# A layer's first keys normalised between two residual additions, with a root of their own

## The chip, the cores and the metric

The kernel runs on one core of a Trainium2 chip (trn2). The metric is the device time of one execution in microseconds (us). The engines are TensorE (PE; PEld is its weight load), VectorE (DVE), ScalarE (ACT), GpSimd (POOL) and SyncE (SP), which issues the DMA transfers.

## The reference

The input is `x`, 8 x 512 x 128 in float32. Two attention blocks with their own side branches come first; the second block's side branch is a stack of six layers, and this stack is most of the program. The change lies in it:

```
for i in range(6):                                  # 8 batches, 512 rows, 128 columns
    x = attn_layer(shift_tokens(x), ...) + x
    x = ffn_layer(shift_tokens(x), ...) + x

attn_layer:                                         # 16 heads of 64
    q, k, v = split(x @ Wqkv)
    q = q / max(norm(q), 1e-12) * qs                # norm per row and head
    k = k / max(norm(k), 1e-12) * ksc
    q = q*cos*scale + rotate_half(q)*sin*scale      # k with 1/scale
    out = local_attention(q, k, v)                  # windows of 32 rows, each with the one before
    return out @ Wo
ffn_layer: layernorm, x @ W1 + b1, a * gelu(gate), @ W2 + b2
```

## The kernel before

**Work and tiles.** The stream `XL` stays in SBUF. Attention takes 128 rows of one batch at a time: 8 batches x 4 tiles = 32 tiles a layer, 192 in all. The FFN takes two batches at a time, `s` = 0 and 1: four pairs a layer. Every engine has its own instruction stream, written by hand, with semaphores between them. The function `tiles` lays out the attention: a `slot` works on three tiles at once, `front` (K, V and Q products, rotation, norms), `mid` (transposes of the normalised K and Q) and `back` (scores, softmax, values, output product). `order` 1 is the slot that has only the layer's first tile, 2 the one with the second, 3 the loop, 4 and 5 the last ones.

**Front, per tile.** TensorE multiplies K (L1471), V (L1481), Q (L1538) into PSUM; the first tile of a layer has code of its own (`first_k` and `first_q` at L1407, V at L1544). ScalarE squares K (L1657) and Q (L1674 or L1690). VectorE multiplies by cosines (L1802) and sines (L1807), adds up the squares (L1812), clamps them (L1861) and makes a first guess of 1/sqrt by integer arithmetic on the bits (L1863). Three Newton steps refine it: y = y * (1.5 - 0.5 * x * y * y). In the tiles from the second on GpSimd does this in 13 small steps of 128x32, K and Q together (L1336 to L1341); in a layer's first tile VectorE does it itself, in 9 steps (L1879 to L1881). GpSimd adds the two halves of the rotation and scales: K at L1324 and L1344, Q at L1347 and L1349. TensorE then transposes K (L1515) and Q (L1551).

**PSUM.** The first tile's Q product lies in banks 6 and 7, which K's transposes use too. So in `order` 2 TensorE waits for more than K's normal form:

```
pe.wait_ge(s_nk, nm)
if order == 2:
    pe.wait_ge(s_aq, nm)
    pe.wait_ge(s_bq, nm)
```

Its V product lies in banks 4 and 5; bank 4 also holds the FFN output of `s` = 1 until VectorE has added it to the stream. So L1544 stands behind `pe.wait_ge(s_xl[1], (l + 1) * PAIRS)`.

**The joint between two layers.** In the last FFN pair TensorE does W2 for `s` = 0 (L1612), then the next layer's first K (L1407), W2 for `s` = 1, and the first Q (L1407). VectorE adds the FFN output to the stream at L1914, once for each `s`, gives SyncE leave to load the next FFN weights (L1922), and goes round its loop to the next layer's first slot. SyncE issues those four loads, and then the windows of V (`ls_vb`, L1268 to L1271) tile by tile as V arrives in SBUF (L1682).

Of the kernel before, what the change touches and what calls it, by code (L numbers as in the profile page):

```python
# [11 lines left out]
ALU = mybir.AluOpType  # L12
ACT = mybir.ActivationFunctionType
AX = mybir.AxisListType

P = 128
# [68 lines left out]
def program(nc, x, consts, wqkv0, wproj0, wff0, rows0, wqkv1, wo1, wqkv, wo, qkscale, w1, w2, cols, b2, out):  # L85
    with ExitStack() as outer:
# [1056 lines left out]
        with ExitStack() as ctx:  # L1143
# [41 lines left out]
            s_fr = sem("rsqrt_steps_first_tile")  # L1185
# [9 lines left out]
            NP = 13  # L1195
            NF = 8 + NRS
            TILES = B * NT
            block = phase(ctx)
# [101 lines left out]
            def _(pool):  # L1300
# [8 lines left out]
                pool.memset(nw[:, 0, :], -0.5).then_inc(s_zero, 1)  # L1309
                pool.memset(nw[:, 1, :], 1.5).then_inc(s_zero, 1)  # L1310
                pool.wait_ge(s_zero, 7)
                v4 = lambda z: z[:, :].rearrange("p (a h e) -> p a h e", a=2, h=H)

                def whole(l, last):
                    def slot(front, mid, back, order):
                        if front:
                            b, t, n = front
                            n, q = l * TILES + n + 1, t % 2
                            y, h, u = rn[:, q, :], nw[:, 2, :], nw[:, 3, :]
                            scale = lambda a: rn[:, q, a * H:a * H + H].unsqueeze(2).to_broadcast([P, H, DH])  # L1320
                            a4, b4 = v4(A[q]), v4(SW)
                            pool.wait_ge(s_ak, n)
                            pool.wait_ge(s_bk, n)
# [419 lines left out]
            def _(dve):  # L1743
                for s in range(2):
                    dve.wait_ge(s_xl[s], PAIRS)
                    dve.wait_ge(f_xt[s], 1)
                dve.wait_ge(s_res, 1)

                def whole(l, last):
                    v4 = lambda z: z[:, :].rearrange("p (a h e) -> p a h e", a=2, h=H)  # L1750
# [40 lines left out]
                    def slot(front, mid, back, order):  # L1791
# [5 lines left out]
                            n = l * TILES + n + 1  # L1797

                        def cosines(a, at, done):
                            src = banks(at, 2).rearrange("p (h e) -> p h e", e=DH)  # L1800
                            tab = TC[:, ft, a, :].unsqueeze(1).to_broadcast([P, H, DH])
                            nc.vector.tensor_tensor(v4(A[fq])[:, a], src, tab, ALU.mult).then_inc(done, 1)  # L1802

                        def sines(a, at, done):
                            src = banks(at, 2).rearrange("p (h e) -> p h e", e=DH)
                            for lo, hi in ((0, h2), (h2, 0)):
                                ins = nc.vector.tensor_tensor(v4(SW)[:, a, :, lo:lo + h2], src[:, :, hi:hi + h2],  # L1807
                                                              TS[:, ft, a, lo:lo + h2].unsqueeze(1).to_broadcast([P, H, h2]), ALU.mult)
                            ins.then_inc(done, 1)

                        def norms(a, done):
                            nc.vector.tensor_reduce(ss[:, fq, a * H:a * H + H], v4(SQ)[:, a], AX.X, ALU.add).then_inc(done, 1)  # L1812

                        if back:
                            for a in range(2):
# [4 lines left out]
                                dve.wait_ge(s_mx, 2 * n - 1 + a)  # L1820
                                nc.vector.tensor_tensor(PR[:, a * T:a * T + T].rearrange("p (i n) -> p i n", n=2 * WIN), so,
                                                        top.unsqueeze(2).to_broadcast([P, H // 2, 2 * WIN]), ALU.subtract).then_inc(s_sub, 1)
                        if front:
                            dve.wait_ge(s_tab, l + 1)
                            dve.wait_ge(s_sqk, nf)
                            cosines(1, K_BANK if order > 1 else K_EARLY, s_ak)
                            if order > 1:
                                dve.wait_ge(s_ck, nf - 1)
                            sines(1, K_BANK if order > 1 else K_EARLY, s_bk)
                        def residual(b, t, n):  # L1830
                            dve.wait_ge(s_w, n)
                            row = XL[:, b, t + 1, :]
# [19 lines left out]
                            nc.vector.tensor_tensor(y2[:, :, H // 2 - 1], last[:, :, 0:DH], r2[:, :, H // 2 - 1].unsqueeze(2).to_broadcast([P, 2, DH]),  # L1852
                                                    ALU.mult).then_inc(s_y, 1)
                        if front:
                            norms(1, s_rdk)
# [7 lines left out]
                            nc.vector.tensor_scalar(rn[:, fq, :].bitcast(I32), norm.bitcast(I32), -0.5, float(0x5F3759DF),  # L1863
                                                    ALU.mult, ALU.add).then_inc(s_rs, 1)
                            if order == 1:
                                dve.wait_ge(s_rs, 2 * nf)
                                y, u = rn[:, fq, :], rf[:, :]
                                done = [0]

                                def rlink(ins):  # L1870
                                    done[0] += 1
                                    if done[0] == 9:
                                        ins.then_inc(s_nw, NP)
                                    else:
                                        ins.then_inc(s_fr, 1)
                                        dve.wait_ge(s_fr, l * 8 + done[0])

                                for _ in range(3):
                                    rlink(nc.vector.tensor_tensor(u, y, y, ALU.mult))  # L1879
                                    rlink(nc.vector.scalar_tensor_tensor(out=u, in0=u, scalar=-0.5, in1=norm, op0=ALU.mult, op1=ALU.mult))  # L1880
                                    rlink(nc.vector.scalar_tensor_tensor(out=y, in0=u, scalar=1.5, in1=y, op0=ALU.add, op1=ALU.mult))  # L1881
# [12 lines left out]
                    def layer(p, more):  # L1894
# [67 lines left out]
```

## Time and profile before

| | |
|---|---|
| median of 3 runs | 4308.8 us (4302.24 to 4313.85) |
| profiled execution | 4308.45 us, of which the span from first to last instruction is 4306.6 us |
| TensorE busy | 4052.7 us, 94% |
| VectorE busy | 3353.2 us, 78% |
| GpSimd busy | 2620.8 us, 61% |
| ScalarE busy | 2358.7 us, 55% |
| mean granted TensorE clock | 0.983 of full speed |

The six layers begin at about 885 us of the span and take some 567 us each, of which the FFN with its four pairs is 75 to 85 us. Busy shares are means over all of it; what counts for a change in one place is which wait ends last there.

### The profile page before, as it was taken

To read this page: it belongs to the slowest core of one execution; us is meant where nothing else is said; L and a number is where in the kernel's file an instruction comes from. 1 tells how busy PE (TensorE), PEld (TensorE's weight loads), DVE (VectorE), ACT (ScalarE), POOL (GpSimd) and SP (SyncE) were. 2 spreads that over 40 slices of the span, in tenths; PEclk is the share of its full clock that TensorE was granted. 3 is DMA by queue.
4 is the path that set the end of the run, shared out by engine and by line. 5 is a ranking of instruction groups with operands and counts; after the bars stand their busy time and mean duration, and the time that the engine had idled before them with its cause. 6 is when DMAs were issued, how large, how long until landed. Compare 5 with 4: busy or idle time off the path is not lost. (4 is left out here: it accounts for less than half of the span.)

```text
span 4306.6 us, 164017 instructions
## 1 busy us (share of the span) xinstructions
PE 4052.7 (94%) x68417; PEld 2645.7 (61%) x68417; DVE 3353.2 (78%) x5648; ACT 2358.7 (55%) x3366; POOL 2620.8 (61%) x3609
## 2 busy tenths in 40 slices
PE   4988999989999999999999999999999999999998
PEld 2554333357776577765776666767667676667665
DVE  7786888868787778886888777887778877777786
ACT  3654777745555455554555545555445555455553
POOL 5552111157875477773878737787457875477772
PEclk9998999999999999999999999999999999999999
DMA  2323111123332133321333213333123322133330
GB/s 76 86 80 79 53 53 59 51 63 78 78 83 66 50 78 80 82 65 47 80 83 78 75 32 87 81 77 78 51 64 83 77 78 72 39 76 81 80 77 21
DMA packets 216795, 298.57 MB, mean 69 GB/s; under 512 B 44241, under 2 KB 110801, under 8 KB 215377
## 3 DMA queue, kind: packets, MB, share of 16 engines
q1 hardware_dynamic: 216144, 288.46, 25.4%
q8 instruction: 583, 9.55, 0.9%
q14 instruction: 68, 0.55, 0.0%
HBM read 58.13 MB, written 14.68 MB: 17 GB/s over the span
## 5 line engine op out<-in xcount | busy, mean ns | idle before, releaser
L1657 ACT ACTIVATE ls_r<-PS 128x1024 f32<-128x1024 f32 x192 | 196.7, 1024 | 741.0 <-PE PS L1471 714.7
L1802 DVE TENSOR_TENSOR ls_a<-PS,TC 128x1024 f32<-128x1024 f32 x384 | 467.8, 1220 | 66.2 <-ACT ls_r L1657 63.6
L1812 DVE TENSOR_REDUCE ls_ss<-ls_r 128x16 f32<-128x1024 f32 x384 | 465.9, 1215 | 64.1 <-ACT ls_r L1690 64.1
L1324 POOL TENSOR_TENSOR ls_a<-ls_a,ls_q 128x1024 f32<-128x1024 f32 x192 | 453.8, 2364 | 97.0 <-DVE ls_q L1807 97.0
L1807 DVE TENSOR_TENSOR ls_q<-PS,TS 128x512 f32<-128x512 f32 x768 | 491.6, 682 | 0.0
L1347 POOL TENSOR_TENSOR ls_a<-ls_a,ls_q 128x1024 f32<-128x1024 f32 x192 | 457.0, 2380 | 2.6 <-DVE ls_a L1802 2.6
L1571 PE MATMUL PS<-WO,ls_r 128*128 128x128 f32 x3072 | 400.3, 284 | 0.5 <-ACT ls_r L1700 0.5
L1690 ACT ACTIVATE ls_r<-PS 128x1024 f32<-128x1024 f32 x186 | 190.9, 1026 | 375.6 <-PE PS L1538 375.6
L1344 POOL TENSOR_TENSOR ls_a<-ls_a,ls_rn 128x1024 f32<-128x1024 f32 x192 | 365.3, 1903 | 29.2 <-DVE ls_rn L1881 14.6
L1538 PE MATMUL PS<-WQ,ls_xsT 128*128 128x512 f32 x744 | 380.2, 635 | 0.0
L1571 PEld LDWEIGHTS PS<-WO,ls_r 128*128 128x128 f32 x3072 | 364.6, 195 | 18.2 <-ACT ls_r L1700 1.9
L1349 POOL TENSOR_TENSOR ls_a<-ls_a,ls_rn 128x1024 f32<-128x1024 f32 x192 | 365.6, 1904 | 15.0
L1471 PE MATMUL PS<-WQ,ls_xsT 128*128 128x512 f32 x744 | 367.3, 616 | 2.2 <-DVE XL L1833 1.4
L1481 PE MATMUL PS<-WQ,ls_xsT 128*128 128x512 f32 x744 | 349.6, 592 | 0.0
L1067 DVE TENSOR_REDUCE mxs<-PS 128x2 f32<-128x1024 f32 x256 | 306.0, 1221 | 46.4 <-PE PS L921 44.1
L1002 ACT ACTIVATE PT<-PS 128x512 f32<-128x512 f32 x512 | 282.0, 599 | 108.9 <-PE PS L930 102.7
L1531 PE MATMUL PS<-ls_vb,ls_q 64*32 64x65 f32 x24576 | 286.6, 226 | 34.1 <-issue 28.0
L1455 PE MATMUL PS<-ls_kT,ls_qT 64*32 64x64 f32 x24576 | 318.0, 225 | 0.0
L1819 DVE TENSOR_REDUCE ls_mx<-PS 128x8 f32<-128x512 f32 x384 | 263.4, 686 | 65.2 <-PE PS L1455 60.9
L1455 PEld LDWEIGHTS PS<-ls_kT,ls_qT 64*32 64x32 f32 x24576 | 280.3, 105 | 50.0 <-issue 43.4
L1848 DVE RECIPROCAL ls_rc<-PS 128x14 f32<-128x14 f32 x192 | 47.2, 246 | 335.5 <-PE PS L1531 335.5
L1531 PEld LDWEIGHTS PS<-ls_vb,ls_q 64*32 64x32 f32 x24576 | 259.7, 105 | 72.2 <-issue 71.9
(271 smaller groups left out, 8489.2 us busy)
## 6 DMA issues: line engine op xcount, KB each, us to landing
ls_vb<-ls_vt SPq DMA_DIRECT2D x1152, 130.0 KB
ls_vb<-ls_vt SPq DMA_DIRECT2D x672, 65.0 KB
QT<-scratch SPq DMA_DIRECT2D x576, 32.0 KB
KT<-scratch SPq DMA_DIRECT2D x576, 32.0 KB
scratch<-WQ SPq DMA_DIRECT2D x96, 128.0 KB, 1.9
ls_xs<-XL SPq DMA_DIRECT2D x42, 256.0 KB, 3.2
WQ<-wqkv SPq DMA_DIRECT2D x6, 1536.0 KB, 6.4
ls_vb<-ls_vz SPq DMA_DIRECT2D x96, 65.0 KB
```

Source lines behind the costliest of these rows:

```text
L1324: pool.tensor_tensor(a4[:, 1], a4[:, 1], b4[:, 1], ALU.add).then_inc(s_ck, 1)
L1344: pool.tensor_tensor(a4[:, 1], a4[:, 1], scale(1), ALU.mult).then_inc(s_nk, 1)
L1347: pool.tensor_tensor(a4[:, 0], a4[:, 0], b4[:, 0], ALU.add).then_inc(s_cq, 1)
L1349: pool.tensor_tensor(a4[:, 0], a4[:, 0], scale(0), ALU.mult).then_inc(s_nq, 1)
L1455: ins = pe.matmul(banks(S_BANK[a])[WIN * w:WIN * w + WIN, i * 2 * WIN:(i + 1) * 2 * WIN], qT[r, i, WIN * w:WIN * w + WIN], kT[r, i, k0:k0 ...
L1471: ins = pe.matmul(banks(K_BANK + c), rows, WQ[:, INNER + c * 512:INNER + c * 512 + 512], start=True, stop=True)
L1531: ins = pe.matmul(o[WIN * w:WIN * w + WIN, at:at + DH + 1], PRT[r, i * P + WIN * w:i * P + WIN * w + WIN], VB[q][r, w, i, :], start=True, ...
L1538: ins = pe.matmul(banks(Q_BANK + c), rows, WQ[:, c * 512:c * 512 + 512], start=True, stop=True)
L1571: ins = pe.matmul(banks(W_BANK)[:, 0:D], YT[:, i * P:i * P + P], WO[:, i, :], start=(i == 0), stop=(i == INNER // P - 1))
L1802: nc.vector.tensor_tensor(v4(A[fq])[:, a], src, tab, ALU.mult).then_inc(done, 1)
L1807: ins = nc.vector.tensor_tensor(v4(SW)[:, a, :, lo:lo + h2], src[:, :, hi:hi + h2], TS[:, ft, a, lo:lo + h2].unsqueeze(1).to_broadcast([P, ...
L1812: nc.vector.tensor_reduce(ss[:, fq, a * H:a * H + H], v4(SQ)[:, a], AX.X, ALU.add).then_inc(done, 1)
```

## The change

**1.** A new function `first_keys(l)` does the K part of a layer's first tile on VectorE: cosines, sines, the norm, and the whole root of K, 16 columns wide, with a semaphore of its own (`k_roots_first_tile`). It is called once before the first layer, and for each later layer between the two residual additions of the last FFN pair. The first slot then does only Q: norm and a second root, 16 columns wide. **2.** The clamp multiplies by -0.5 as well, so the norms hold -x/2; the bit guess has another constant to match, and GpSimd's 13 steps become 12. **3.** In the first tile GpSimd waits for K's root ahead of K's scaling, and for Q's root only ahead of Q's scaling.

```diff
@@ GpSimd, per tile
-                            y, h, u = rn[:, q, :], nw[:, 2, :], nw[:, 3, :]
+                            y, h, u = rn[:, q, :], ss[:, q, :], nw[:, 3, :]
...
                             if order == 1:
-                                pool.wait_ge(s_nw, n * NP)
+                                pool.wait_ge(s_kf, l + 1)
                             else:
                                 pool.wait_ge(s_rs, 2 * n)
-                                link(pool.tensor_tensor(h, ss[:, q, :], nw[:, 0, :], ALU.mult))
                                 for _ in range(3):
...
                             pool.tensor_tensor(a4[:, 0], a4[:, 0], b4[:, 0], ALU.add).then_inc(s_cq, 1)
+                            if order == 1:
+                                pool.wait_ge(s_nw, n * NP)
@@ VectorE, new
+                def halved(x):
+                    return nc.vector.tensor_scalar(x, x, 1e-24, -0.5, ALU.max, ALU.mult)
...
+                def first_keys(l):
+                    nf = l * TILES + 1
+                    dve.wait_ge(s_tab, l + 1)
+                    dve.wait_ge(s_sqk, nf)
+                    cosines_of(0, 1, K_EARLY, s_ak)
+                    sines_of(0, 1, K_EARLY, s_bk)
+                    norms_of(0, 1, s_rdk)
+                    dve.wait_ge(s_rdk, nf)
+                    x, y, u = ss[:, 0, H:2 * H], rn[:, 0, H:2 * H], rf[:, H:2 * H]
+                    halved(x).then_inc(s_fr, 1)
+                    dve.wait_ge(s_fr, l * 18 + 1)
+                    guessed(y, x).then_inc(s_fr, 1)
+                    dve.wait_ge(s_fr, l * 18 + 2)
+                    refined(l, y, x, u, 2, s_kf, 1)
+
+                first_keys(0)
@@ VectorE, first slot
-                        if front:
+                        if front and order > 1:
                             dve.wait_ge(s_tab, l + 1)
                             dve.wait_ge(s_sqk, nf)
...
-                            norm = ss[:, fq, :]
-                            nc.vector.tensor_scalar(norm, norm, 1e-24, None, ALU.max).then_inc(s_rs, 1)
+                            cols_ = slice(0, 2 * H if order > 1 else H)
+                            x, y = ss[:, fq, cols_], rn[:, fq, cols_]
+                            halved(x).then_inc(s_rs, 1)
...
+                                refined(l, y, x, rf[:, 0:H], 10, s_nw, NP)
@@ VectorE, residual additions of an FFN pair
                                                     R[s][:, T:2 * T].rearrange("p (t d) -> p t d", t=NT), ALU.add).then_inc(s_xl[s], 1)
+                            if not more and not last and s == 0:
+                                first_keys(l + 1)
```

How the change moves VectorE's instructions at the joint: before, the two residual additions stand together (`XL<-PS,ls_r`), and behind the loop's branch come K's cosines (`ls_a`), its sines (`ls_q`), both norms (`ls_ss`) and one root of 32 columns (`ls_rn`, `ls_rf`):

```order
L1914 TENSOR_TENSOR XL<-PS,ls_r 128x512 [waits a0_rows_summed,a0_rows_centred]
L1914 TENSOR_TENSOR XL<-PS,ls_r 128x512 [waits a0_rows_squared,a0_weights_loaded]
L1922 MEMSET ls_mx 128x1
L1924 REGISTER_ALU
L1924 COMPARE_AND_BRANCH
L1802 TENSOR_TENSOR ls_a<-PS,TC 128x1024 [waits k_squares,tables]
L1807 TENSOR_TENSOR ls_q<-PS,TS 128x16x32 x2
L1812 TENSOR_REDUCE ls_ss<-ls_r 128x16
L1812 TENSOR_REDUCE ls_ss<-ls_r 128x16 [waits q_squares]
L1861 TENSOR_SCALAR ls_ss<-ls_ss 128x32 [waits q_norms,k_norms]
L1863 TENSOR_SCALAR ls_rn<-ls_ss 128x32 [waits rsqrt_first]
L1879 TENSOR_TENSOR ls_rf<-ls_rn 128x32 [waits rsqrt_first]
```

After the change the K part, of which the first seven instructions are shown, stands between the additions; the rest of its chain, eight more steps, follows in the place of the dots, and Q's norm and root follow the branch:

```order
L1952 TENSOR_TENSOR XL<-PS,ls_r 128x512 [waits a0_rows_squared,a0_weights_loaded]
L1754 TENSOR_TENSOR ls_a<-PS,TC 128x1024 [waits k_squares]
L1759 TENSOR_TENSOR ls_q<-PS,TS 128x16x32 x2
L1764 TENSOR_REDUCE ls_ss<-ls_r 128x16
L1767 TENSOR_SCALAR ls_ss<-ls_ss 128x16 [waits k_norms]
L1770 TENSOR_SCALAR ls_rn<-ls_ss 128x16 [waits rsqrt_steps_first_tile]
L1778 TENSOR_TENSOR ls_rf<-ls_rn 128x16 [waits rsqrt_steps_first_tile]
...
L1952 TENSOR_TENSOR XL<-PS,ls_r 128x512 [waits a0_rows_centred,a0_qkv_weights_loaded]
L1962 MEMSET ls_mx 128x1
L1964 COMPARE_AND_BRANCH
L1764 TENSOR_REDUCE ls_ss<-ls_r 128x16 [waits q_squares]
L1767 TENSOR_SCALAR ls_ss<-ls_ss 128x16 [waits q_norms,k_norms]
```

So the second addition moves behind 15 instructions, and Q's norm and root no longer share theirs with K. (A semaphore that is used again is shown under its first name: those in the rows of the additions are the FFN's.)

GpSimd's root of a tile (`ls_nw`, `ls_rn`) before, from its first step to the end of the first of three rounds:

```order
L1324 TENSOR_TENSOR ls_a<-ls_a,ls_q 128x1024 [waits k_sin,k_cos]
L1336 TENSOR_TENSOR ls_nw<-ls_ss,ls_nw 128x32 [waits rsqrt_first]
L1338 TENSOR_TENSOR ls_nw<-ls_rn 128x32 [waits rsqrt_steps]
L1339 TENSOR_TENSOR ls_nw<-ls_nw 128x32 [waits rsqrt_steps]
L1340 TENSOR_TENSOR ls_nw<-ls_nw 128x32 [waits rsqrt_steps]
L1341 TENSOR_TENSOR ls_rn<-ls_rn,ls_nw 128x32 [waits rsqrt_steps]
```

and after:

```order
L1323 TENSOR_TENSOR ls_a<-ls_a,ls_q 128x1024 [waits k_sin,k_cos]
L1336 TENSOR_TENSOR ls_nw<-ls_rn 128x32 [waits rsqrt_first]
L1337 TENSOR_TENSOR ls_nw<-ls_nw,ls_ss 128x32 [waits rsqrt_steps]
L1338 TENSOR_TENSOR ls_nw<-ls_nw 128x32 [waits rsqrt_steps]
L1339 TENSOR_TENSOR ls_rn<-ls_rn,ls_nw 128x32 [waits rsqrt_steps]
```

The first step, which multiplied the norms by -0.5, is gone; the second step of a round now reads the norms themselves.

## Rows read from the trace of the kernel before

**Rows 1.** The page, engines: busy us (share of the span), instructions.

```profile
PE 4052.7 (94%) x68417; PEld 2645.7 (61%) x68417; DVE 3353.2 (78%) x5648; ACT 2358.7 (55%) x3366; POOL 2620.8 (61%) x3609
```

**Rows 2.** Waits of TensorE, 950 to 1360 us: us in total, times, longest.

```profile
PE PS L1531 <- issue: 2.8, 8, 0.9
PE PS L1506 <- ACT ls_q L1662: 0.7, 1, 0.7
```

**Rows 3.** Waits of TensorE over the whole span.

```profile
PE PS L1515 <- DVE ls_a L1802: 18.6, 6, 3.5
...
PE PS L1551 <- POOL ls_a L1349: 8.6, 7, 1.7
```

**Rows 4.** Time line, fifth joint, VectorE: start us, us, what [idle before <- releaser].

```profile
3723.25 0.69 DVE L1914 TENSOR_TENSOR XL<-PS,ls_r 128x512 f32<-128x512 f32 x1 [3.71 <-PE PS L1612]
...
3723.87 1.22 DVE L1802 TENSOR_TENSOR ls_a<-PS,TC 128x1024 f32<-128x1024 f32 x1
...
3726.20 2.33 DVE L1812 TENSOR_REDUCE ls_ss<-ls_r 128x16 f32<-128x1024 f32 x2
...
3728.64 0.18 DVE L1861 TENSOR_SCALAR ls_ss<-ls_ss 128x32 f32<-128x32 f32 x1
...
3731.06 1.28 DVE L1807 TENSOR_TENSOR ls_q<-PS,TS 128x512 f32<-128x512 f32 x2
```

**Rows 5.** Time line, fifth joint, the other engines.

```profile
3720.51 1.02 ACT L1657 ACTIVATE ls_r<-PS 128x1024 f32<-128x1024 f32 x1 [5.78 <-PE PS L1407]
...
3724.70 1.88 PE L1544 MATMUL PS<-WQ,ls_xsT 128*128 128x512 f32 x4
...
3733.58 1.94 PE L1515 MATMUL PS<-CT,ls_a 128*128 128x128 f32 x8 [3.48 <-DVE ls_a L1802]
...
3736.00 1.90 POOL L1349 TENSOR_TENSOR ls_a<-ls_a,ls_rn 128x1024 f32<-128x1024 f32 x1
...
3738.05 1.07 PE L1551 MATMUL PS<-CT,ls_a 128*128 128x128 f32 x8
```

**Rows 6.** Groups by line: count, then busy us, mean ns of one, and idle before.

```profile
L1812 DVE TENSOR_REDUCE ls_ss<-ls_r 128x16 f32<-128x1024 f32 x384 | 465.9, 1215 | 64.1 <-ACT ls_r L1690 64.1
...
L113 DVE TENSOR_TENSOR ls_fs<-ls_fs 128x8 f32<-128x8 f32 x72 | 12.0, 167 | 2.5
```

**Rows 7.** Line 1879 alone: ns minimum/median/maximum, first and last start.

```profile
L1879 DVE TENSOR_TENSOR ls_rf<-ls_rn x18: 191/192/193, 895.0 to 3730.4; 128x32 f32<-128x32 f32 x18
```

**Rows 8.** Time line, start of the first layer.

```profile
888.71 1.02 ACT L1657 ACTIVATE ls_r<-PS 128x1024 f32<-128x1024 f32 x1 [2.57 <-PE PS L1407]
...
889.76 1.23 DVE L1802 TENSOR_TENSOR ls_a<-PS,TC 128x1024 f32<-128x1024 f32 x1 [9.91 <-ACT ls_r L1657]
...
896.98 1.28 DVE L1807 TENSOR_TENSOR ls_q<-PS,TS 128x512 f32<-128x512 f32 x2
```

**Rows 9.** Time line, last tile of the last layer's attention.

```profile
4192.95 0.26 POOL L1336 TENSOR_TENSOR ls_nw<-ls_ss,ls_nw 128x32 f32<-128x32 f32 x1 [1.66 <-DVE ls_rn L1863]
...
4197.22 1.90 POOL L1344 TENSOR_TENSOR ls_a<-ls_a,ls_rn 128x1024 f32<-128x1024 f32 x1
...
4203.63 1.06 PE L1551 MATMUL PS<-CT,ls_a 128*128 128x128 f32 x8 [1.73 <-POOL ls_a L1349]
...
4207.58 0.69 DVE L1819 TENSOR_REDUCE ls_mx<-PS 128x8 f32<-128x512 f32 x1 [0.93 <-PE PS L1455]
```

**Rows 10.** Stretch of the fifth joint: length, busy us of each engine, PEclk, DMA.

```profile
3733.50:3735.30 1.80, 1.72 (x8) 1.75 (x9) 1.80 (x3) 0.00 (x0) 1.74 (x1) 0.50 0.78 205
```

**Rows 11.** Time line, first joint, V product, V windows and third V copy.

```profile
1455.06 1.98 PE L1544 MATMUL PS<-WQ,ls_xsT 128*128 128x512 f32 x4 [0.38 <-issue]
...
1468.98 3.03 SPq L1271 DMA_DIRECT2D ls_vb<-ls_vt  x3
...
1477.74 1.02 ACT L1682 ACTIVATE ls_vt<-PS 128x1024 f32<-128x1024 f32 x1
```

**Rows 12.** DMA issues by line: count, KB each, median us to landing.

```profile
scratch<-WQ SPq DMA_DIRECT2D x96, 128.0 KB, 1.9
```

More of the change, by code:

```diff
@@ L1184, in program @@
             s_rdk, s_rdq, s_rs, s_nw = sem("k_norms"), sem("q_norms"), sem("rsqrt_first"), sem("rsqrt_steps")
-            s_fr = sem("rsqrt_steps_first_tile")
+            s_fr, s_kf = sem("rsqrt_steps_first_tile"), sem("k_roots_first_tile")
             s_ck, s_cq, s_nk, s_nq = sem("k_rotated"), sem("q_rotated"), sem("k_normal"), sem("q_normal")
@@ L1194, in program @@
             f_ch = sem("f_chain")
-            NP = 13
+            NP = 12
             NF = 8 + NRS
@@ L1308, in _ @@
                 pool.memset(kT[:, :, 0:WIN], 0.0).then_inc(s_zero, 1)
-                pool.memset(nw[:, 0, :], -0.5).then_inc(s_zero, 1)
                 pool.memset(nw[:, 1, :], 1.5).then_inc(s_zero, 1)
-                pool.wait_ge(s_zero, 7)
+                pool.wait_ge(s_zero, 6)
                 v4 = lambda z: z[:, :].rearrange("p (a h e) -> p a h e", a=2, h=H)
@@ L1747, in _, with cosines_of, sines_of @@
                 dve.wait_ge(s_res, 1)
+                v4 = lambda z: z[:, :].rearrange("p (a h e) -> p a h e", a=2, h=H)
+                h2 = DH // 2
+                def cosines_of(ft, a, at, done):
+                    src = banks(at, 2).rearrange("p (h e) -> p h e", e=DH)
+                    tab = TC[:, ft, a, :].unsqueeze(1).to_broadcast([P, H, DH])
+                    nc.vector.tensor_tensor(v4(A[ft % 2])[:, a], src, tab, ALU.mult).then_inc(done, 1)
+                def sines_of(ft, a, at, done):
+                    src = banks(at, 2).rearrange("p (h e) -> p h e", e=DH)
+                    for lo, hi in ((0, h2), (h2, 0)):
+                        ins = nc.vector.tensor_tensor(v4(SW)[:, a, :, lo:lo + h2], src[:, :, hi:hi + h2],
+                                                      TS[:, ft, a, lo:lo + h2].unsqueeze(1).to_broadcast([P, H, h2]), ALU.mult)
+                    ins.then_inc(done, 1)
@@ new lines, in norms_of, with guessed @@
+                def norms_of(fq, a, done):
+                    nc.vector.tensor_reduce(ss[:, fq, a * H:a * H + H], v4(SQ)[:, a], AX.X, ALU.add).then_inc(done, 1)
+                def halved(x):
+                    return nc.vector.tensor_scalar(x, x, 1e-24, -0.5, ALU.max, ALU.mult)
+                def guessed(y, x):
+                    return nc.vector.tensor_scalar(y.bitcast(I32), x.bitcast(I32), -0.5, float(0x5F3759DF - 2 ** 30 - 2 ** 22),
+                                                   ALU.mult, ALU.add)
@@ new lines, in refined @@
+                def refined(l, y, x, u, before, sem_, count):
+                    ops = []
+                    for i in range(3):
+                        for j in range(3):
+                            if j == 0:
+                                ins = nc.vector.tensor_tensor(u, y, y, ALU.mult)
+                            elif j == 1:
+                                ins = nc.vector.tensor_tensor(u, u, x, ALU.mult)
+                            else:
+                                ins = nc.vector.scalar_tensor_tensor(out=y, in0=u, scalar=1.5, in1=y, op0=ALU.add, op1=ALU.mult)
+                            if (i, j) == (2, 2):
+                                ins.then_inc(sem_, count)
+                            else:
+                                ins.then_inc(s_fr, 1)
+                                before += 1
+                                dve.wait_ge(s_fr, l * 18 + before)
@@ L1799, in cosines @@
                         def cosines(a, at, done):
-                            src = banks(at, 2).rearrange("p (h e) -> p h e", e=DH)
-                            tab = TC[:, ft, a, :].unsqueeze(1).to_broadcast([P, H, DH])
-                            nc.vector.tensor_tensor(v4(A[fq])[:, a], src, tab, ALU.mult).then_inc(done, 1)
+                            cosines_of(ft, a, at, done)
                         def sines(a, at, done):
[L1805 to L1809, printed above, removed]
+                            sines_of(ft, a, at, done)
                         def norms(a, done):
-                            nc.vector.tensor_reduce(ss[:, fq, a * H:a * H + H], v4(SQ)[:, a], AX.X, ALU.add).then_inc(done, 1)
+                            norms_of(fq, a, done)
                         if back:
@@ L1822, in slot @@
                                                         top.unsqueeze(2).to_broadcast([P, H // 2, 2 * WIN]), ALU.subtract).then_inc(s_sub, 1)
-                        if front:
+                        if front and order > 1:
                             dve.wait_ge(s_tab, l + 1)
                             dve.wait_ge(s_sqk, nf)
[L1826 to L1829, printed above, removed]
+                            cosines(1, K_BANK, s_ak)
+                            dve.wait_ge(s_ck, nf - 1)
+                            sines(1, K_BANK, s_bk)
                         def residual(b, t, n):
@@ L1854, in slot @@
                         if front:
-                            norms(1, s_rdk)
+                            if order > 1:
+                                norms(1, s_rdk)
                             dve.wait_ge(s_sqq, nf)
@@ L1859, in slot @@
                             dve.wait_ge(s_rdq, nf)
-                            norm = ss[:, fq, :]
-                            nc.vector.tensor_scalar(norm, norm, 1e-24, None, ALU.max).then_inc(s_rs, 1)
+                            cols_ = slice(0, 2 * H if order > 1 else H)
+                            x, y = ss[:, fq, cols_], rn[:, fq, cols_]
+                            halved(x).then_inc(s_rs, 1)
                             dve.wait_ge(s_rs, 2 * nf - 1)
-                            nc.vector.tensor_scalar(rn[:, fq, :].bitcast(I32), norm.bitcast(I32), -0.5, float(0x5F3759DF),
-                                                    ALU.mult, ALU.add).then_inc(s_rs, 1)
+                            guessed(y, x).then_inc(s_rs, 1)
                             if order == 1:
                                 dve.wait_ge(s_rs, 2 * nf)
[L1867 to L1881, printed above, removed]
+                                refined(l, y, x, rf[:, 0:H], 10, s_nw, NP)
                             if order > 1:
```

## The prediction

> **What bounds the kernel now.** I read the page first: TensorE is busy for 94% of the span [rows 1]. Busy time alone does not say that it is the limit, so I then read TensorE's waits over 410 us in the middle of the first attention loop: 3.5 us in all, none of them on GpSimd or VectorE roots [rows 2]. Inside the loop the matmuls follow each other, and nothing that GpSimd does earlier can show. Over the whole span, however, TensorE does wait on the two engines that the change touches: 18.6 us, six times, for VectorE's Q cosines, and 8.6 us, seven times, for GpSimd's scaled Q [rows 3]. The six are the first tile of each of the six layers; six of the seven are the last tile of each layer's attention. Only these twelve places can pay or cost. At a layer's end I then read the time line, where a wait stands in brackets: VectorE idles 3.71 us between the two residual additions, then does the new layer's K and Q work in one stretch, and TensorE stands still for 3.48 us until the Q cosines are there (K's transposes go to the banks in which the early Q lies) [rows 4, 5].
>
> **The change, part by part.** *What the root costs alone.* From the clamp L1861 to Q's sines L1807 the 11-instruction chain takes 3731.06 - 3728.64 = 2.42 us at 32 columns [rows 4]. The change makes two such chains, each 16 wide. No row shows 16 columns. A 128x8 step takes 167 ns [rows 6] and a 128x32 one 192 ns [rows 7], so about 1 ns a column; 16 columns should save 0.016 us a step, and a chain takes 2.42 - 11 x 0.016 = 2.24 us. Bounds: 2.16 us (every step at the 8-wide price) and 2.42 us (no saving). So splitting the root nearly doubles it.
>
> Against that stands the Trainium skill, "VectorE: DVE Perf Modes", section on the TRN2 errata: an instruction that reads SBUF pays a fixed latency whatever its size. By that alone a chain would stay at 2.42 us and the sum below would end about 2 us higher; the rows show a small saving beside a large fixed part, and go before it.
>
> *The first layer* has no residual additions to hide in; `first_keys(0)` simply stands ahead of the Q work. Before, K cosines to Q sines took 896.98 - 889.76 = 7.22 us [rows 8]. Now they take K's cosines and sines, 3726.20 - 3723.87 = 2.33; then twice a norm of 1.22 [rows 6], 0.11 until its clamp (3728.64 less the end of the norm pair, 3728.53) and a chain of 2.24: 2.33 + 2 x 3.57 = 9.47 us [rows 4]. **+2.25 us**, all on the path, because K's transposes wait for Q's cosines and not for K's normal form.
>
> *The five joints between layers.* The K cosines can start when ScalarE has squared K, at 3720.51 + 1.02 = 3721.53 [rows 5], plus 0.03 for the hand-over (889.76 against 889.73 in rows 8): 2.31 us earlier than 3723.87. From there to Q's sines the new order needs 9.47 us and the second residual addition, 0.62 (3723.87 - 3723.25) [rows 4]; before it was 3731.06 - 3723.87 = 7.19. Net 9.47 + 0.62 - 7.19 - 2.31 = +0.59 us. The gap is filled, but with more new work than it holds. Behind Q's cosines everything is a chain: GpSimd's add and scaling, then Q's transposes L1551, 4.47 us after K's transposes L1515 [rows 5]; of the other four joints three read 4.46 to 4.48 and one 5.14. So **5 x 0.59 = +2.95 us**.
>
> What is queued behind: the second residual addition waits until K's root is through, 3721.56 + 2.33 + 3.57 = 3727.46 instead of 3723.25. The V product L1544 waits for it (its banks hold that FFN output), and starts at 3728.2 instead of 3724.70, 3.5 us late; behind it on TensorE stand the next K and V products. The three took 5.40 us (from 3724.70 to 3.48 us ahead of 3733.58 [rows 5]) and would end at 3733.6, just before K's transposes are free to go at 3734.17. I cost this lateness at nothing: the cover is TensorE's former idle time, and it is used up. SyncE's weight loads and the first V windows come later too (rivals 2 and 3).
>
> *K's normal form in A* comes earlier on GpSimd, but the transposes wait for the Q banks: nothing.
>
> *One step fewer on GpSimd.* The factor -0.5 moves into VectorE's clamp, which keeps its instruction count. On GpSimd 13 steps take 4197.22 - 4192.95 = 4.27 us, 0.33 each [rows 9]. In 180 of 186 tiles this buys nothing [rows 2]. In a layer's last tile GpSimd runs from the root to the scaled Q without a gap, TensorE waits 1.73 us for it, and VectorE behind that waits 0.93 us for the scores [rows 9]: the 0.33 passes through. **6 x 0.33 = -1.97 us**.
>
> *Sum:* +2.25 + 2.95 - 1.97 = +3.2 us on the profiled execution's 4308.45 us: **4311.7 us**. That execution lies 0.35 us below the median of the three runs, so the forecast is 0.07% above the median. With the chain's bounds, 12 chains by -0.08 to +0.18 us, the sum is +2.3 to +5.4.
>
> **The rivals.** *1. The narrow chain is cheap, and the joint gains.* Were a step's price proportional to its width, a chain would take 1.21 us: K cosines to Q sines 7.41 us, so +0.2 at the start and 7.41 + 0.62 - 7.19 - 2.31 = -1.47 at each joint, with the last tiles -9.1 us: 4299 us. For it: the 2.31 us of idle time are real. Against: 167 ns at a quarter of the width [rows 6, 7]. It decides below 1.95 us a chain. Chance 0.09.
>
> *2. The clock (slower).* After its idle time TensorE ran K's transposes at a granted clock of 0.50, the 1.2 GHz level [rows 10]: eight in 1.94 us [rows 5]. Now the idle time lies ahead of the three products (from about 3724.7, where the V product used to follow the early Q product, to 3728.2). If they run at the lower level as long as the transposes and the product behind them did, about 1.7 us are lost; they end at 3735.3, V's copy takes 1.1, the Q product 1.98 [rows 11], and that ends at 3738.4, still before the scaled Q at 3738.64. So it decides beyond about 1.9 us. Wholly at 1.2 GHz they would take 10.8 us, and L1551 would come at 3742.1, +3.4 us a joint: +17, 4329 us. The Trainium skill, "TensorE: Matmul & The Clock Gate", section on HAM oscillation, says the same of waits ahead of matmuls: the array starts throttled each time. Chance 0.13, most of it short of the whole price.
>
> *3. The V windows come late.* At the first joint SyncE issued the last window of the second tile by 1472.01, and ScalarE's third V copy, which waits for them, ran at 1477.74 [rows 11]: 5.73 us. The windows move by 3.5 us (5.1 with a slow V product), the copy by 0.59, which leaves 1.2 to 2.8 us for landing. Another 128 KB transfer lands in 1.9 us [rows 12]. Up to 1.5 us at four joints (the last joint has more room): +6, 4318 us. Chance 0.12.
>
> *4. The change does nothing measurable:* the start is partly hidden and the joint even. 4307 us, as -1.97 stays. Chance 0.08. *5.* The tile loop is bound by GpSimd after all: 186 x 0.33 = -61 us, 4250 us; rows 2 speak against it. Chance 0.02.
>
> **How the numbers follow.** Forecast 0.56; rivals 0.09, 0.13, 0.12, 0.08, 0.02. The three runs of before lie 11.6 us apart, about 0.3%, which is also what one can tell from no change: 12.9 us. The likeliest case with this spread is 4304 to 4319; reaching towards rivals 1, 2 and 3, the range is **4301 to 4322**. Slower by over 0.3% means above 4321.7, which only the dearer half of rival 2, or 2 and 3 together, reach: 0.10. Faster means below 4295.9: rival 5 and little of rival 1: 0.05. Within: 0.85.
>
> **What would show it.** At the joints: VectorE busy from the K squares to the second residual, that addition some 4 us later after the first one, K's 16-wide chain at 2.2 to 2.4 us, V products 3 us late, Q's cosines 0.6 us later against the first residual. In layer 1: K's transposes 2.2 us later after K's cosines. At the end of attention: TensorE's wait for GpSimd down from 1.7 to 1.4 us. The forecast is wrong if a chain takes under 1.95 us, if the products after the new idle time lose over 1.9 us, if the third V copy waits, or if the tile loop itself changes its pace.

## The result, and the profile after

The changed kernel takes 4325.77 us (median of 6 runs, 4322.02 to 4329.0) against 4310.36 us for the kernel before (6 runs, 4302.24 to 4313.85): a ratio of 1.0034, 95% interval 1.0024 to 1.0045. It is slower, and by five times the forecast of +3.2 us. The profiled execution took 4322.02 us, 13.6 us more than that of before.

The page of the profile after, engines: busy us (share of the span), instructions.

```profile
PE 4052.5 (94%) x68417; PEld 2646.0 (61%) x68417; DVE 3376.1 (78%) x5714; ACT 2359.1 (55%) x3366; POOL 2569.1 (59%) x3422
```

Against [rows 1] TensorE works as long as before, GpSimd 51.7 us less, and **VectorE 22.9 us more**. Its 66 new instructions (a root of 11 for six layers) explain at most 66 x 0.175 = 11.6 us of that. The groups by line of the changed kernel (count, then busy us, mean ns of one, and idle before) show most of the rest:

```profile
L1767 DVE TENSOR_SCALAR ls_ss<-ls_ss 128x32 f32<-128x32 f32 x186 | 33.8, 182 | 19.7
...
L1767 DVE TENSOR_SCALAR ls_ss<-ls_ss 128x16 f32<-128x16 f32 x12 | 8.4, 700 | 0.8
L1778 DVE TENSOR_TENSOR ls_rf<-ls_rn 128x16 f32<-128x16 f32 x36 | 8.3, 231 | 1.2
```

The clamp L1767 takes 182 ns at 32 columns and 700 ns at 16, and L1778, elsewhere 0.17 us, 231. An instruction that gets dearer with half the work is not working all that time. The time line of the first joint says what it does; VectorE first (start us, us, what [idle before <- releaser]):

```profile
1457.81 1.22 DVE L1754 TENSOR_TENSOR ls_a<-PS,TC 128x1024 f32<-128x1024 f32 x1 [2.01 <-ACT ls_r L1657]
...
1460.15 1.21 DVE L1764 TENSOR_REDUCE ls_ss<-ls_r 128x16 f32<-128x1024 f32 x1
1461.39 1.36 DVE L1767 TENSOR_SCALAR ls_ss<-ls_ss 128x16 f32<-128x16 f32 x1
...
1469.00 1.28 DVE L1759 TENSOR_TENSOR ls_q<-PS,TS 128x512 f32<-128x512 f32 x2
```

GpSimd in the same stretch:

```profile
1460.38 2.34 POOL L1323 TENSOR_TENSOR ls_a<-ls_a,ls_q 128x1024 f32<-128x1024 f32 x1 [15.05 <-DVE ls_q L1759]
1464.92 1.90 POOL L1342 TENSOR_TENSOR ls_a<-ls_a,ls_rn 128x1024 f32<-128x1024 f32 x1 [2.20 <-DVE ls_rn L1782]
```

GpSimd's add of K's rotation runs from 1460.38 to 1462.72. The clamp begins beside it and ends at 1462.75: it has stood still, and its 1.36 us are 0.17 of work and 1.19 of waiting. The norm L1764 beside the same add took its usual 1.21 us. So in this kernel one kind of VectorE instruction is held by a GpSimd instruction over SBUF and another is not. The start of layer 1 shows it twice, VectorE and GpSimd:

```profile
888.67 1.23 DVE L1754 TENSOR_TENSOR ls_a<-PS,TC 128x1024 f32<-128x1024 f32 x1 [9.54 <-ACT ls_r L1657]
...
892.25 1.37 DVE L1767 TENSOR_SCALAR ls_ss<-ls_ss 128x16 f32<-128x16 f32 x1
...
897.19 0.54 DVE L1767 TENSOR_SCALAR ls_ss<-ls_ss 128x16 f32<-128x16 f32 x1
...
899.81 1.28 DVE L1759 TENSOR_TENSOR ls_q<-PS,TS 128x512 f32<-128x512 f32 x2
```

```profile
891.24 2.35 POOL L1323 TENSOR_TENSOR ls_a<-ls_a,ls_q 128x1024 f32<-128x1024 f32 x1 [9.48 <-DVE ls_q L1759]
895.80 1.90 POOL L1342 TENSOR_TENSOR ls_a<-ls_a,ls_rn 128x1024 f32<-128x1024 f32 x1 [2.21 <-DVE ls_rn L1782]
```

K's clamp ends with the add, Q's clamp with the scaling of K (895.80 + 1.90 = 897.70). At the last joint the add comes 2.5 us late, 8.04 us behind the layer's first K product and not 5.54 (why stayed open; some kernels below show it there, some not), and a two-input step of the chain is caught instead, GpSimd and VectorE:

```profile
3739.18 2.37 POOL L1323 TENSOR_TENSOR ls_a<-ls_a,ls_q 128x1024 f32<-128x1024 f32 x1 [17.54 <-issue]
```

```profile
3737.70 0.17 DVE L1767 TENSOR_SCALAR ls_ss<-ls_ss 128x16 f32<-128x16 f32 x1
...
3739.37 2.20 DVE L1778 TENSOR_TENSOR ls_rf<-ls_rn 128x16 f32<-128x16 f32 x1
```

The Trainium skill, "SBUF — State Buffer", section "Who interferes with whom", states this as a rule: VectorE and GpSimd share one pair of SBUF ports under an exclusive lock; a VectorE instruction in a two-port mode (a `tensor_scalar` can enter one) or with two SBUF inputs and a GpSimd instruction that reads SBUF shut each other out, and whichever started first keeps the ports until it ends; a `tensor_reduce` never contends here. The trace agrees: the clamp 1.36 for 0.17 us, the two-input step 2.20 for 0.17, the norm 1.21 beside the add as without it. The other order stands in the trace of the kernel before, far from the change: an add of GpSimd (L735, 1.26 us at its shortest) that began at 43.26 us, 0.02 us behind a two-input VectorE step of 0.69 us (L591), took 1.80 us.

**The sum.** I take the time from a layer's first K product (L1407) to Q's first transposes (L1551). TensorE before and after at the first joint:

```profile
1448.40 1.88 PE L1407 MATMUL PS<-WQ,ls_xsT 128*128 128x512 f32 x4
...
1467.99 0.74 PE L1551 MATMUL PS<-CT,ls_a 128*128 128x128 f32 x5
```

```profile
1454.84 1.88 PE L1407 MATMUL PS<-WQ,ls_xsT 128*128 128x512 f32 x4
...
1465.50 2.98 PE L1544 MATMUL PS<-WQ,ls_xsT 128*128 128x512 f32 x4 [4.38 <-DVE XL L1952]
...
1472.45 1.04 PE L1515 MATMUL PS<-CT,ls_a 128*128 128x128 f32 x8
...
1476.04 1.06 PE L1551 MATMUL PS<-CT,ls_a 128*128 128x128 f32 x8 [0.33 <-POOL ls_a L1349]
```

That is 19.59 us before and 21.20 after. All six places, in us, with the four kernels below that matter most:

| kernel | layer 1 | joint 1 | 2 | 3 | 4 | 5 |
|---|---|---|---|---|---|---|
| before | 19.08 | 19.59 | 19.59 | 19.58 | 20.25 | 19.46 |
| changed | 23.32 | 21.20 | 21.19 | 21.19 | 21.23 | 22.01 |
| norm_twice | 23.31 | 21.33 | 21.20 | 21.20 | 21.19 | 23.73 |
| two_norms | 22.95 | 22.12 | 22.32 | 21.95 | 22.33 | 23.45 |
| two_norms_late_scale | 21.56 | 20.67 | 20.01 | 19.99 | 19.99 | 20.59 |
| rotation_only | 19.17 | 18.19 | 18.18 | 18.18 | 18.19 | 18.10 |

Changed less before: 4.24 + 1.61 + 1.60 + 1.61 + 0.98 + 2.55 = +12.6 us. The ends of attention give back 2.1 us (the time from TensorE's first products on the stream for the FFN, L1397, to the output product L1571 of the layer's last tile but one fell by 0.25 to 0.44 us each; to the end of the last tile's output product the six differences scatter from -1.1 to +0.8 us and sum to -1.7), where GpSimd's twelve steps now take 4210.21 - 4206.28 = 3.93 us against 4.27 in [rows 9], and TensorE waits 1.12 us against 1.73. GpSimd and TensorE there:

```profile
4206.28 0.24 POOL L1336 TENSOR_TENSOR ls_nw<-ls_rn 128x32 f32<-128x32 f32 x1 [2.12 <-DVE ls_rn L1770]
...
4210.21 1.90 POOL L1342 TENSOR_TENSOR ls_a<-ls_a,ls_rn 128x1024 f32<-128x1024 f32 x1
```

```profile
4216.61 1.06 PE L1551 MATMUL PS<-CT,ls_a 128*128 128x128 f32 x8 [1.12 <-POOL ls_a L1349]
```

Together +10.5 us. The remaining 3.1 us between the two profiled executions lie spread over the loops of the layers, whose lengths differ by up to 4 us a layer from profile to profile in both directions; I assign them to nothing.

### The profile page after: what moved, and what is told of

It reads as the page before. It is cut to its first block and busy times, and to the rows that moved or that the text cites. A ratio compares the mean times of both kernels' runs of the same rounds, so it can differ in the third digit from the quotient of the medians.

```text
span 4320.2 us, 163785 instructions
## 1 busy us (share of the span) xinstructions
PE 4052.5 (94%) x68417; PEld 2646.0 (61%) x68417; DVE 3376.1 (78%) x5714; ACT 2359.1 (55%) x3366; POOL 2569.1 (59%) x3422
## 5 line engine op out<-in xcount | busy, mean ns | idle before, releaser
L1764 DVE TENSOR_REDUCE ls_ss<-ls_r 128x16 f32<-128x1024 f32 x384 | 466.3, 1214 | 58.7 <-ACT ls_r L1690 58.5
L1336 POOL TENSOR_TENSOR ls_nw<-ls_rn 128x32 f32<-128x32 f32 x558 | 133.2, 239 | 473.6 <-DVE ls_rn L1770 444.5
L1571 PE MATMUL PS<-WO,ls_r 128*128 128x128 f32 x3072 | 400.9, 285 | 0.5 <-ACT ls_r L1700 0.5
L1342 POOL TENSOR_TENSOR ls_a<-ls_a,ls_rn 128x1024 f32<-128x1024 f32 x192 | 365.1, 1902 | 26.1 <-DVE ls_rn L1782 11.6
L1571 PEld LDWEIGHTS PS<-WO,ls_r 128*128 128x128 f32 x3072 | 365.3, 195 | 18.3 <-ACT ls_r L1700 1.9
```

The source lines that it names most:

```text
L1571: ins = pe.matmul(banks(W_BANK)[:, 0:D], YT[:, i * P:i * P + P], WO[:, i, :], start=(i == 0), stop=(i == INNER // P - 1))
```

## The experiments

My theory after the result: the excess is the port lock. One norm between sines and clamp (1.24 us) no longer covers GpSimd's add (2.34 us), as the two norms of before did (2.33 us, [rows 4]). Rivals: the second chain itself is dear; or the late V product and its clock (the prediction's rival 2). Each ratio below is to runs of the kernel before that were made beside that run. Their medians were 4312.62 us for short_root, residual_first, add_behind_roots and rotation_only, 4316.6 for norm_twice, split_add and two_norms, and 4317.09 for two_norms_late_scale, so the ratios can be compared with the changed kernel's 1.0034, and the times less well.

**short_root.** The kernel before with only the step taken from GpSimd's root; VectorE's clamp multiplies by -0.5:

```
-    link(pool.tensor_tensor(h, ss[:, q, :], nw[:, 0, :], ALU.mult))
+    (y, h, u = rn[:, q, :], ss[:, q, :], nw[:, 3, :]; clamp: ALU.max, then ALU.mult by -0.5)
```

> The kernel before with only GpSimd's root one step shorter (12 steps, the factor -0.5 in VectorE's clamp); keys and the joint stay as before. If the ends of attention are the only places that it touches: six times -0.33 us, 2 us less than before, within what can be told from no change. If the shorter root upsets the pace of the tile loop, which would explain the part of the change's +15 us that its start and joints do not show: about 5 us more than before.

Measured: 4314.37 us, ratio 1.0000 (0.9991 to 1.0009). The trace has some 2 us at the ends of attention, up to the same product, but the interval is 8 us wide, so that the time does not show them. The step is not what made the change slower.

**residual_first.** The changed kernel with the second residual addition between K's sines and K's norm:

```
     sines_of(0, 1, K_EARLY, s_bk)
+    between()                      # at a joint: the residual addition of s = 1
     norms_of(0, 1, s_rdk)
```

> The changed kernel with the second residual addition between K's sines and K's norm. Theory held (a small VectorE instruction from SBUF to SBUF does not end while GpSimd's 128x1024 add or scaling runs): K's clamp at the first four joints falls from 1.36 us to about 0.74, because it starts 0.62 later under the same add, and Q's clamp, which now has no addition ahead of it, meets K's scaling and rises from 0.17 to about 0.8; K cosines to Q sines stays near 11.2 us and the time near that of the changed kernel. Rival (the first step of the narrow chain is slow by itself): K's clamp stays at 1.36, Q's at 0.17. Either way V's product comes some 4 us earlier and TensorE's idle time ahead of it goes.

Measured: 4324.05 us, ratio 1.0025 (1.0015 to 1.0035). At the first joint, VectorE, GpSimd and TensorE:

```profile
1463.64 0.77 DVE L1767 TENSOR_SCALAR ls_ss<-ls_ss 128x16 f32<-128x16 f32 x1
```

```profile
1462.03 2.35 POOL L1323 TENSOR_TENSOR ls_a<-ls_a,ls_q 128x1024 f32<-128x1024 f32 x1 [15.04 <-DVE ls_q L1759]
```

```profile
1473.11 1.94 PE L1515 MATMUL PS<-CT,ls_a 128*128 128x128 f32 x8 [4.55 <-DVE ls_a L1754]
```

The clamp's wait shrinks by the 0.6 us of the addition before it, and still ends with the add (1464.38 and 1464.41). Q's clamp was expected to rise to 0.8 us and took 0.23: it came later than forecast, when K's scaling was nearly through. The V product (at 1463.15, in 1.98 us) is early and no longer slow, but the first four joints take 21.6 to 21.8 us, not less: TensorE now idles 4.55 us ahead of K's transposes, which run eight in 1.94 us, as in [rows 5]. So the late V product was not the cause. It even spared something here: with TensorE idle right ahead of them, the transposes and the Q product behind them (3.62 us, 1.98 in the changed kernel) run slow, and Q's transposes start 0.76 us behind the scaled Q instead of 0.15.

**add_behind_roots.** The changed kernel, where GpSimd starts the first K's add only when both roots are done:

```
+    if order == 1:
+        pool.wait_ge(s_nw, n * NP)
     ...
     pool.tensor_tensor(a4[:, 1], a4[:, 1], b4[:, 1], ALU.add).then_inc(s_ck, 1)
```

> The changed kernel, but in a layer's first tile GpSimd starts K's add only when both of VectorE's roots are through, so that none of its large instructions runs beside them. Theory held: every clamp and step takes 0.17 to 0.18 us, K cosines to Q sines falls from 11.2 to 10.0 us at the joints and from 11.1 to 9.4 at the start; K's scaling then ends late and takes back more than that (scaled Q 18.7 us after K's cosines against 18.3): about 2 us more than the changed kernel. Rival (the first step is slow by itself): the 1.36 us stays, and scaled Q comes 1.2 us later still, some 8 us more than the changed kernel.

Measured: 4331.32 us, ratio 1.0037 (1.0023 to 1.0052). VectorE and TensorE at the first joint:

```profile
1457.38 1.23 DVE L1754 TENSOR_TENSOR ls_a<-PS,TC 128x1024 f32<-128x1024 f32 x1 [2.01 <-ACT ls_r L1657]
...
1460.96 0.17 DVE L1767 TENSOR_SCALAR ls_ss<-ls_ss 128x16 f32<-128x16 f32 x1
...
1463.15 0.68 DVE L1952 TENSOR_TENSOR XL<-PS,ls_r 128x512 f32<-128x512 f32 x1
...
1467.39 1.28 DVE L1759 TENSOR_TENSOR ls_q<-PS,TS 128x512 f32<-128x512 f32 x2
```

```profile
1472.01 1.23 PE L1515 MATMUL PS<-CT,ls_a 128*128 128x128 f32 x8 [2.71 <-POOL ls_a L1344]
```

Without GpSimd beside it the clamp takes 0.17 us, a chain 1463.15 - 1460.96 = 2.19, and from K's cosines to Q's sines it is 10.01 us: the prediction's 9.47 + 0.62 = 10.09. But the add and the scaling of K are late now, K's transposes wait 2.71 us for them, and the joint takes 21.99 us, 0.8 more than in the changed kernel where 0.4 was expected. It is the clamp's 0.17 us, and not the time of these four runs, that speaks against the rival. The work that collides is needed there.

**rotation_only.** Of the change only K's cosines and sines between the additions, and the shorter root; norms and one joint root of 32 columns stay in the slot, where before had them:

```
     cosines_of(0, 1, K_EARLY, s_ak)
     sines_of(0, 1, K_EARLY, s_bk)
-    (K's norm and root)
```

> The kernel before with GpSimd's shorter root, and between the residual additions only K's cosines and sines; both norms and one root of 32 columns stay together behind the loop. Theory held: two norms cover GpSimd's add again, the clamp takes 0.18 us; K cosines start 2.3 us earlier, the residual costs 0.6, and Q's norm then waits for Q's squares: Q's sines 1.4 us earlier than before at each joint, scaled Q too: 5 x -1.4 and 6 x -0.33, -9 us against before, 4301 us, ratio 0.998. If the joint is not bounded by VectorE's chain: only the -2.

Measured: 4301.04 us (4293.65 to 4305.48), ratio 0.9974 (0.9964 to 0.9984): faster than both kernels. VectorE and GpSimd at the first joint:

```profile
1453.19 1.23 DVE L1752 TENSOR_TENSOR ls_a<-PS,TC 128x1024 f32<-128x1024 f32 x1 [2.01 <-ACT ls_r L1655]
...
1458.99 0.18 DVE L1765 TENSOR_SCALAR ls_ss<-ls_ss 128x32 f32<-128x32 f32 x1
...
1461.41 1.28 DVE L1757 TENSOR_TENSOR ls_q<-PS,TS 128x512 f32<-128x512 f32 x2
```

```profile
1455.75 2.35 POOL L1323 TENSOR_TENSOR ls_a<-ls_a,ls_q 128x1024 f32<-128x1024 f32 x1 [15.05 <-DVE ls_q L1757]
```

The add ends at 1458.10, ahead of the clamp: a residual addition and two norms cover it. That the clamp is 32 columns wide does not protect it: in the second tile of this kernel it begins at 1469.13, beside the next add (1468.21, 2.35 us), and takes 1.47 us. The joint takes 18.19 us, 1.40 less than before. The five joints make -7.6 us and the ends of attention some -2; the medians differ by -11.6. Moving the rotation was the good part of the change; TensorE's next wait there is for GpSimd's scaled Q, 1.69 us.

**norm_twice.** The changed kernel plus work that has no use, as long as the missing cover:

```
+    nc.vector.tensor_reduce(rf[:, H:2 * H], v4(SQ)[:, 1], AX.X, ALU.add)
     norms_of(0, 1, s_rdk)
```

> The changed kernel with K's norm of the first tile taken twice (the first into a scratch that the root overwrites), so that 1.21 us of extra VectorE work stands between K's sines and K's clamp; the output is unchanged. Theory (the clamp is held only by GpSimd's K add beside it): the extra norm fills the time that the clamp now stands still, the clamp takes 0.17 to 0.3 us instead of 1.36 at the start of layer 1 and at the first four joints, and from K's first product to Q's transposes nothing changes by over 0.25 us (23.3 us at the start, 21.2 at the joints); the time stays at that of the changed kernel, 4326 us, ratio to before 1.0025 to 1.0045. Rival (a 128x16 root is dear by itself, or K's clamp waits for something on VectorE): the norm adds its 1.21 us six times, joints of 22.4 us, 4333 us, ratio 1.0050.

Measured: 4327.53 us, ratio 1.0029 (1.0018 to 1.0039), with the changed kernel inside the interval. VectorE and GpSimd at the first joint:

```profile
1459.01 1.21 DVE L1796 TENSOR_REDUCE ls_rf<-ls_r 128x16 f32<-128x1024 f32 x1
1460.13 1.21 DVE L1764 TENSOR_REDUCE ls_ss<-ls_r 128x16 f32<-128x1024 f32 x1
1461.37 0.24 DVE L1767 TENSOR_SCALAR ls_ss<-ls_ss 128x16 f32<-128x16 f32 x1
```

```profile
1459.23 2.35 POOL L1323 TENSOR_TENSOR ls_a<-ls_a,ls_q 128x1024 f32<-128x1024 f32 x1 [15.05 <-DVE ls_q L1759]
```

1.2 us more work on VectorE, and layer 1 and the first four joints are the same within 0.13 us. The added norm fits into the time in which the clamp had stood still. (At the last joint, where the add came late again, the extra norm is not free: 23.73 against 22.01 us.)

**split_add.** The changed kernel with GpSimd's add of a layer's first K in two halves:

```
+    pool.tensor_tensor(a4[:, 1, 0:H // 2], a4[:, 1, 0:H // 2], b4[:, 1, 0:H // 2], ALU.add)
+    pool.tensor_tensor(a4[:, 1, H // 2:], a4[:, 1, H // 2:], b4[:, 1, H // 2:], ALU.add).then_inc(s_ck, 1)
```

> The changed kernel with GpSimd's add of the first tile's K in two halves of 128x512 (about 1.17 us each). Theory (a small VectorE instruction waits for the end of the GpSimd instruction that is under way): the clamp gets in at the end of the first half, so it takes about 0.3 us instead of 1.36, and a later step of the same root is held behind the second half, up to 1.2 us; the place as a whole is unchanged within 0.3 us. Rival (both engines share the memory, and the clamp is slowed as long as any add runs): the clamp still takes 1.3 us or more and no later step stalls.

Measured: 4322.11 us, a single run. GpSimd and VectorE at the first joint:

```profile
1460.70 1.26 POOL L1324 TENSOR_TENSOR ls_a<-ls_a,ls_q 128x512 f32<-128x512 f32 x1 [15.04 <-DVE ls_q L1763]
1461.92 1.26 POOL L1325 TENSOR_TENSOR ls_a<-ls_a,ls_q 128x512 f32<-128x512 f32 x1
```

```profile
1461.71 0.28 DVE L1771 TENSOR_SCALAR ls_ss<-ls_ss 128x16 f32<-128x16 f32 x1
1462.03 1.19 DVE L1774 TENSOR_SCALAR ls_rn<-ls_ss 128x16 int32<-128x16 int32 x1
```

The clamp gets in when the first half ends (0.28 us, not 1.36), and the next instruction is held until the second half ends. It is a lock by instruction, not a share of bandwidth: cutting the neighbour moves the wait from one step to the next, and the sum stays (the joint takes 21.18 us).

**two_norms.** Rotation between the additions, then both norms, K's root, Q's root. This was to show what the split root costs without a collision:

```
     norms(0, s_rdq)
+    if order == 1:
+        key_root(l)
```

> The changed kernel with only K's cosines and sines between the two residual additions; then both norms, K's root, Q's root. This keeps the split root and takes away what stood beside GpSimd's K add. Theory (moving the rotation is worth 1.4 us a joint, splitting the root costs one narrow chain, the collision the rest): all clamps 0.17 to 0.2 us; 2.0 us more than the kernel with the joined root at each place (two chains of 2.2 and 2.26 us for one of 2.42): 20.2 us at the joints, 21.2 us at the start; time 4313 us, up to 4318, ratio to before 1.000 to 1.002. Rival (the split itself is what costs, collision or not): 21.2 us at the joints and 23.3 at the start as in the changed kernel, 4325 us, ratio 1.0035.

Measured: 4327.38 us, ratio 1.0026 (1.0016 to 1.0037), 22.0 to 22.3 us at the first four joints: my forecast of 20.2 missed, and so did the rival's 21.2. GpSimd and VectorE at the first joint:

```profile
1463.99 1.90 POOL L1342 TENSOR_TENSOR ls_a<-ls_a,ls_rn 128x1024 f32<-128x1024 f32 x1 [3.03 <-DVE ls_rn L1782]
```

```profile
1464.03 1.89 DVE L1770 TENSOR_SCALAR ls_rn<-ls_ss 128x16 int32<-128x16 int32 x1
```

K's clamp is free now (0.17 us; at the last joint, where the add came late, it is held again), but K's finished root lets GpSimd scale K beside Q's root, and Q's second step waits 1.72 us for it. I had overlooked that the split itself makes a neighbour for the second root.

**two_norms_late_scale.** The same, with that neighbour put behind Q's root:

```
-    pool.wait_ge(s_kf, l + 1)
+    pool.wait_ge(s_nw, n * NP)
     ...
     pool.tensor_tensor(a4[:, 1], a4[:, 1], scale(1), ALU.mult)
```

> As two_norms, but GpSimd scales the first tile's K by its root only when Q's root is done too, so that no GpSimd work over the shared memory stands beside either root. Theory (the excess of two_norms over its forecast was the second step of Q's root, 1.89 us, held until GpSimd's scaling of K, 1.90 us, ended): every step of both roots takes 0.17 to 0.2 us, from K's first product to Q's transposes 20.2 us at the joints and 21.2 us at the start, as two_norms was to show; against the kernel with the joined root the split costs one narrow chain, 2.0 us at each of six places, 12 us: time about that of before, ratio 0.999 to 1.001. Rival (what cost in two_norms was the split and not the neighbour): 22 us at the joints, ratio 1.0026 as there, or more, since K's scaling is late.

Measured: 4313.99 us, ratio 0.9995 (0.9985 to 1.0004). VectorE and GpSimd at the first joint:

```profile
1459.46 0.17 DVE L1765 TENSOR_SCALAR ls_ss<-ls_ss 128x16 f32<-128x16 f32 x1
...
1461.63 0.17 DVE L1765 TENSOR_SCALAR ls_ss<-ls_ss 128x16 f32<-128x16 f32 x1
...
1463.88 1.28 DVE L1757 TENSOR_TENSOR ls_q<-PS,TS 128x512 f32<-128x512 f32 x2
```

```profile
1464.04 1.90 POOL L1342 TENSOR_TENSOR ls_a<-ls_a,ls_rn 128x1024 f32<-128x1024 f32 x1 [5.29 <-DVE ls_rn L1780]
```

At the joints every step is at 0.17 us (at the start of layer 1 one clamp takes 0.37), and all six places lie within 0.5 us of the forecast (20.0 to 20.7 at the joints, 21.56 at the start). Against rotation_only the six places of the table cost 12.8 us more: 11.1 are the second chain on VectorE, and the rest lies at the start and at joints 1 and 5, where TensorE's Q product, and not the scaled Q, is the last to end. The changed kernel stands another 7.3 us above that.

## Why the prediction was wrong, point by point

- **What bounds the kernel: right.** The difference lies at the starts of the layers and the ends of attention; in the loop GpSimd's shorter root bought nothing (rival 5 fell).
- **What the root costs alone: right.** 2.24 us forecast, 2.19 measured where nothing runs beside it.
- **The step that failed** is "0.11 until its clamp ... and a chain of 2.24", in the terms for the start and the joints. The clamp's price was taken from [rows 4], where two norms stand ahead of it. I cut the norms to one and kept the price. So the sum left out the time for which GpSimd's instruction holds the chain: 1.57 us at the start of layer 1, 1.19 at each of the first four joints, 2.03 at the last. The row that I did not set beside it, of the kernel before at the fifth joint:

```profile
3726.43 2.36 POOL L1324 TENSOR_TENSOR ls_a<-ls_a,ls_q 128x1024 f32<-128x1024 f32 x1 [17.37 <-DVE ls_q L1807]
```

  It ends at 3728.79, and the clamp of [rows 4], begun at 3728.64, ended at 3728.82: it already fitted by nothing. The kernel before also has the held instruction itself, in the last layer's FFN, VectorE and GpSimd:

```profile
4230.96 1.19 DVE L111 TENSOR_SCALAR ls_fs<-ls_fs 128x8 int32<-128x8 int32 x1
```

```profile
4229.63 2.49 POOL L1370 TENSOR_TENSOR ls_r<-ls_r,X 128x512 f32<-128x512 f32 x2
```

  1.19 us for 8 columns, ending with GpSimd's pair at 4232.12: with these rows 1.2 us a place, +7 us, could have been forecast. It is no single case there. The groups by line of the kernel before show a step of 4 columns that is dearer on average than the 8-column step of [rows 6]; 18 of its 48 begin inside GpSimd's L1364, and each of these takes 0.51 us:

```profile
L1773 DVE TENSOR_SCALAR ls_fs<-ls_fs 128x4 f32<-128x4 f32 x48 | 15.2, 318 | 1.7
```

- **The first layer: mis-sized,** +2.25 forecast, +4.24 measured. K's cosines to Q's sines took 899.81 - 888.67 = 11.14 us and not 9.47: 1.20 and 0.37 are the two held clamps, and 0.1 stays without a name. The other 0.3 us lie ahead of K's cosines (0.1) and behind Q's sines (0.2).
- **The joints: mis-sized,** +0.59 forecast, 0.98 to 2.55 measured, 8.35 in all. 1.19 us (2.03 at the last) are the held instruction; without it the first three come to +0.4 each. The 0.98 is the fourth joint, where the kernel before took 20.25 us in its profile and short_root 19.57.
- **The late products at no cost: nearly right.** They ran slow after the new idle time, at a mean granted clock between its two levels: 6.95 us (1465.50 to 1472.45) for 5.40, so 1.55 lost, where the prediction had 1.7. K's transposes so came about 1 us behind Q's cosines, but then ran at the full clock, and Q's transposes still waited 0.33 us for GpSimd. That the lateness and the faster transposes cancel was not in the prediction; so far the term held by luck. Rival 2 stayed below its point of decision. The V product's stretch in the changed kernel (from:to and length, busy us of PE, PEld, DVE, ACT and POOL, PEclk, DMA share, GB/s), with a granted clock of 0.65; over the next 2.4 us it was 0.70, then 1.00:

```profile
1465.50:1468.30 2.80, 2.80 (x5) 1.17 (x6) 2.45 (x9) 0.00 (x0) 1.32 (x1) 0.65 0.55 173
```

- **The ends of attention: right,** -1.97 forecast, -2.1 measured up to the output product of the last tile but one. What is left of it behind that product the traces do not show clearly.
- **Rival 3 fell:** the third V copy ran straight behind other work. **Rival 1** fell with the chain's 2.19 us. **Rival 4** missed as well. The mechanism that decided was none of the five, and none of the prediction's signs of being wrong asked for it: a sixth, VectorE held by GpSimd's instructions over SBUF.

The sum with the held instructions put in, 3.2 + 1.57 + 4 x 1.19 + 2.03 = +11.6 us, comes near the +10.5 us measured at these places.

## What to carry to other kernels

A duration belongs to the neighbours that its row had. When a change shortens what stands between two instructions, list what the other engines run at that moment, and look for rows in which a small instruction is unaccountably long and ends with another engine's instruction. Between VectorE and GpSimd on SBUF, put reductions or PSUM-fed work beside GpSimd's long instructions, and chains of small SBUF steps behind them, as far as nothing waits for GpSimd's result (in add_behind_roots something did).

## What the runs showed of the hardware that was not expected

- A VectorE `tensor_scalar` of 128x16 in SBUF takes 0.17 us, but up to 1.93 us beside a GpSimd instruction over SBUF (two_norms, last joint); a two-input step took 2.20 us. Both end within 0.05 us of the GpSimd instruction's end. A clamp of 32 columns is held too (1.47 us for 0.18).
- The wait goes by instruction: with the 2.34 us add cut in two halves of 1.26 us, the first waiter took 0.28 us and the second 1.19.
- A `tensor_reduce` from SBUF (1.21 us beside the add) was not held, nor were steps with one of their two operands in PSUM: in the kernel before, 29 multiplications by cosines (1.21 us) lie inside GpSimd's add of Q (L1347), and none took over 0.02 us longer.
